# One stacked f32r matmul for the low-rank update at the end of a two-layer attention and FFN kernel

## The chip, the core and the metric

The kernel runs on one core of a Trainium2 chip. Times are device microseconds of one execution of the program; runs of one kernel are compared by their median. The core has five engines with their own instruction streams: TensorE (PE in the profile, its weight loads PEld), VectorE (DVE), ScalarE (ACT), GpSimd (POOL) and SyncE (SP), which here only sends DMAs. They wait for each other through semaphores.

## The reference, cut to what matters

Two layers, each a cross-attention and an FFN with a residual, on x of 8 x 128 tokens by 512. The change lies in the last FFN, FFN1:

```python
H = einsum('btd,od->bto', x, W) + b
z = einsum('btd,dr->btr', x, A)                      # rank 32
...                                                  # logits from H[:, :, :8] and z, softmax, top-2 mask: weights
p_mix = einsum('bte,er->btr', weights_full, LiMEs)   # weights_full: the same for both tokens of a pair
delta = einsum('btr,ro->bto', z * p_mix, Bmat) * scaling
return H + delta
```

`x` in these lines is the layer-normed x; the result is added to x.

## The kernel before

Engine programs are written out by hand: each engine has one function with its instructions in order, and `wait_ge(semaphore, count)` where it must wait. There is no scheduler. The 1024 tokens are 8 blocks of 128 (NB = 8), or two halves of 512 columns. x stands in SBUF as 8 blocks of 128x512, tokens on partitions.

Large matrix products use split operands: a value v is kept as hi = v rounded to f32r and lo = v - hi, also f32r. `product` (lines 433 to 435) then issues three f32r matmuls for one product, hi by hi, hi by lo and lo by hi, into the same PSUM bank. Small products use plain f32.

The end of the program, FFN1, runs so:

- SP loads W and A early. When the last scores are done it sends five small loads (line 420): B's matrix `b_mat` (32x512), `limes`, `pick`, `b_bc` and `z_bias`, all counted on `ffn1_loaded`. GpSimd's `add_b` (line 1096), which adds the bias b to x, VectorE's `evac_z` (line 1468) and TensorE's small product (line 804) wait for the count of all five.
- TensorE makes z and the eight blocks of H (`z_half`, `big_h`); VectorE adds each H block to x (`add_h`, line 1344). In between VectorE works through the routing, a chain of small operations on 128x32 values (lines 1480 to 1526): maximum, GpSimd's all-reduce of it (line 1193), scaling, two exponentials on ScalarE (lines 1068 and 1070), mask and normalisation. Three `add_h` stand inside this chain and wait for TensorE's H blocks.
- TensorE transposes the weights (line 812), VectorE copies them to `wT` (line 1529), TensorE multiplies by `limes` (line 815), which gives p_mix for the token pairs in PSUM, and VectorE computes `zp` = 0.5 z p_mix (line 1535) in two halves, 32 partitions by 512 tokens each, f32.
- For each block TensorE multiplies `zp` by `b_mat` (line 820, f32, 32 contraction rows, 512 columns) into one of two PSUM banks, in turn. VectorE adds the bank to x (line 1541, `f1.done`), and SP stores the block (line 423, 256 KB). Matmul b waits for the add of block b - 2, whose bank it takes.

ScalarE has no work in FFN1 besides the two exponentials once the last normalised block is split; GpSimd none after the all-reduce.

Of the kernel before, what the change touches and what calls it, by code (L numbers as in the profile page):

```python
# [28 lines left out]
P = 128  # L29
# [158 lines left out]
class Ffn1Sems:  # L188


    def __init__(self, sem, prefix):
        self.z = sem(f"{prefix}_z")
        self.z_evac = sem(f"{prefix}_z_evac")
        self.small = sem(f"{prefix}_small")
        self.dve = sem(f"{prefix}_dve")
        self.allmax = sem(f"{prefix}_allmax")
        self.exp = sem(f"{prefix}_exp")
        self.w = sem(f"{prefix}_w")
        self.wT = sem(f"{prefix}_wT")
        self.wT_evac = sem(f"{prefix}_wT_evac")  # L200
        self.pmix = sem(f"{prefix}_pmix")
        self.zp = sem(f"{prefix}_zp")
        self.H = sem(f"{prefix}_H")
        self.H_added = sem(f"{prefix}_H_added")
        self.delta = sem(f"{prefix}_delta")
        self.done = sem(f"{prefix}_done")
        self.b_added = sem(f"{prefix}_b_added")


def build_program(nc, A, out):  # L210
# [16 lines left out]
    with ExitStack() as ctx:  # L227
        def sb(name, shape, dt=F32, stack=ctx):
            return stack.enter_context(nc.sbuf_tensor(name, shape, dt))
# [52 lines left out]
        with ExitStack() as st:  # L282

            ZH = RANK + NE
            zT = sb("zT", [ZH, TOK], stack=st)
            zp = sb("zp", [RANK, TOK], stack=st)
            wT = sb("wT", [NE, HALF], stack=st)
            b_mat = sb("b_mat", [RANK, HID], stack=st)
            limes = sb("limes", [NE, RANK], stack=st)
            pick = sb("pick", [ZH, 2 * NE], stack=st)  # L290
            z_bias = sb("z_bias", [ZH, 1], stack=st)
            b_bc = sb("b_bc", [P, HID], stack=st)

            AC = HALF // P
            hd = sb("hd", [P, 2, AC, NE], stack=st)
            absmax = sb("absmax", [P, 2], stack=st)
            allmax = sb("allmax", [P, 2], stack=st)
            lg = [sb(f"lg{i}", [P, AC, NE], stack=st) for i in range(8)]
            row = [sb(f"row{i}", [P, AC], stack=st) for i in range(6)]
            top8b = sb("top8b", [P, AC, 8], stack=st)  # L300

        work = ctx.enter_context(nc.psum_tensor("work", [P, 4, 512], F32))
        pt = ctx.enter_context(nc.psum_tensor("pt", [P, 2, 512], F32))
# [70 lines left out]
        @block.sync  # L374
        def _(sp):
            def load(raw, src, loaded, lo_done, n):

                sp.wait_ge(lo_done, n)
                sp.dma_start(raw, src).then_inc(loaded, 16)


            sp.dma_start(kv_raw[:, 0:768], A["l0_kv"][0]).then_inc(kv_loaded, 16)
            for k in range(KT):
                sp.dma_start(qT[:, k, :], A["ctxT"][:, k, :]).then_inc(c_loaded[k], 16)
            sp.dma_start(x[:, 0:4, :], A["x"][0:4].rearrange("b t d -> t b d")).then_inc(x_loaded[0], 16)
            sp.dma_start(ident[:, :], A["ident"]).then_inc(const_loaded, 16)
            sp.dma_start(gate_raw[:, :, :], A["gate"]).then_inc(const_loaded, 16)
            sp.dma_start(q_raw[:, 0:1536], A["l0_q"][0]).then_inc(q_loaded, 16)
            sp.dma_start(x[:, 4:8, :], A["x"][4:8].rearrange("b t d -> t b d")).then_inc(x_loaded[1], 16)
            sp.dma_start(o_raw[:, 0:1536], A["l0_o"][0]).then_inc(o_loaded, 16)  # L390
            sp.dma_start(bo_bc[:, :], A["bo"]).then_inc(bo_loaded, 16)
            with sp.Fori(1, L0.kv_heads) as it:
                load(kv_raw[:, 0:768], A["l0_kv"][it], kv_loaded, kv_lo_done, it)
                load(q_raw[:, 0:1536], A["l0_q"][it], q_loaded, q_lo_done, it)
                load(o_raw[:, 0:1536], A["l0_o"][it], o_loaded, o_lo_done, it)
            load(kv_raw[:, 0:1024], A["fc1"], kv_loaded, kv_lo_done, FC1)
            load(q_raw[:, 0:512], A["expert"], q_loaded, q_lo_done, EXPERT)
            load(o_raw[:, 0:1024], A["fc2"], o_loaded, o_lo_done, FC2)

            sp.wait_ge(S0.y_done, L0.kv_heads * NB)  # L400
            sp.wait_ge(S0.o_lo_done, L0.kv_heads * NB)
            sp.dma_start(gamma[:, :], A["gamma"]).then_inc(ffn0_loaded, 16)
            sp.dma_start(beta[:, :], A["beta"]).then_inc(ffn0_loaded, 16)
            load(q_raw[:, :], A["up"][0], q_loaded, q_lo_done, UP)
            load(o_raw[:, :], A["down"][0], o_loaded, o_lo_done, DOWN)
            load(q_raw[:, :], A["up"][1], q_loaded, q_lo_done, UP + 1)
            load(kv_raw[:, 0:1030], A["l1_kv"][0], kv_loaded, kv_lo_done, L1.kv0)
            load(o_raw[:, :], A["down"][1], o_loaded, o_lo_done, DOWN + 1)
            load(q_raw[:, :], A["l1_q"][0], q_loaded, q_lo_done, L1.q0)
            load(o_raw[:, :], A["l1_o"][0], o_loaded, o_lo_done, L1.o0)  # L410
            with sp.Fori(1, L1.kv_heads) as it:
                load(kv_raw[:, 0:1030], A["l1_kv"][it], kv_loaded, kv_lo_done, it + L1.kv0)
                load(q_raw[:, :], A["l1_q"][it], q_loaded, q_lo_done, it + L1.q0)
                load(o_raw[:, :], A["l1_o"][it], o_loaded, o_lo_done, it + L1.o0)
            load(kv_raw[:, 0:KT * ZH], A["A"], kv_loaded, kv_lo_done, F1_A)
            load(q_raw[:, :], A["W"], q_loaded, q_lo_done, F1_W)

            sp.wait_ge(S1.scores_done, L1.kv_heads * NB)
            for dst, src in ((b_mat, "Bmat"), (limes, "LiMEs"), (pick, "pick"), (b_bc, "b"), (z_bias, "z_bias")):
                sp.dma_start(dst[:, :], A[src]).then_inc(ffn1_loaded, 16)  # L420
            for b in range(NB):
                sp.wait_ge(f1.done, b + 1)
                sp.dma_start(out[b], x[:, b, :]).then_inc(out_stored, 16)
            sp.wait_ge(out_stored, 16 * NB)
# [3 lines left out]
        def _(pe):  # L428
# [367 lines left out]
            z_half(1)  # L796
            big_h(4)

            pe.wait_ge(ffn1_loaded, 80)
            pe.wait_ge(f1.z_evac, 2)  # L800
            pe.wait_ge(S1.y_added, L1.kv_heads * NB)
            small = pt[:, 0, 0:2 * AC * NE].rearrange("p (a c e) -> p a c e", a=2, c=AC)
# [10 lines left out]
            mm.then_inc(f1.wT, 1)  # L813
            pe.wait_ge(f1.wT_evac, 1)
            pe.matmul(yb[0:RANK, :], limes[:, :], wT[:, :], start=True, stop=True).then_inc(f1.pmix, 1)
            for b in range(NB):
                pe.wait_ge(f1.zp, 1 if b < 4 else 2)
                if b >= 2:
                    pe.wait_ge(f1.done, b - 1)
                pe.matmul(d2[b % 2], zp[:, b * P:(b + 1) * P], b_mat[:, :], start=True, stop=True)\  # L820
                    .then_inc(f1.delta, 1)


# [1 line left out]
        def _(act):  # L825
# [238 lines left out]
            norm_hi(N[3], 6)  # L1064
            norm_hi(N[3], 7)

            act.wait_ge(f1.dve, 10)
            act.activation(lg[2][:, :, :], lg[1][:, :, :], ACT.Exp).then_inc(f1.exp, 1)
            act.wait_ge(f1.dve, 13 + AC + 1)
            act.activation(lg[4][:, :, :], lg[3][:, :, :], ACT.Exp, scale=-2.0).then_inc(f1.exp, 1)  # L1070


        @block.gpsimd
        def _(pool):
# [16 lines left out]

            def add_b(b):

                pool.wait_ge(ffn1_loaded, 80)
                pool.wait_ge(N[3].xn, b + 1)
                pool.tensor_tensor(x[:, b, :], x[:, b, :], b_bc[:, :], ALU.add).then_inc(f1.b_added, 1)

# [93 lines left out]
                add_b(b)  # L1191
            pool.wait_ge(f1.dve, 1)
            pool.partition_all_reduce(allmax[:, :], absmax[:, :], P, RMAX).then_inc(f1.allmax, 1)


        @block.vector
        def _(dve):
# [266 lines left out]

            def evac_z(half):
                dve.wait_ge(f1.z, half + 1)
                dve.wait_ge(ffn1_loaded, 80)
                dve.tensor_scalar(zT[:, half * HALF:(half + 1) * HALF], work[0:ZH, L1.last_bank["z", half], :],
                                  z_bias[:, :], None, ALU.add).then_inc(f1.z_evac, 1)

# [60 lines left out]
            for half in range(2):  # L1531

                pairs = slice(half * HALF // 2, (half + 1) * HALF // 2)
                of_pairs = lambda t: t[0:RANK, :].rearrange("p (a two) -> p a two", two=2)[:, pairs, :]
                dve.scalar_tensor_tensor(out=of_pairs(zp), in0=of_pairs(zT), scalar=0.5,
                                         in1=yb[0:RANK, pairs].unsqueeze(2).broadcast_to([RANK, HALF // 2, 2]),
                                         op0=ALU.mult, op1=ALU.mult).then_inc(f1.zp, 1)
            for b in range(NB):
                dve.wait_ge(f1.delta, b + 1)
                dve.wait_ge(f1.H_added, b + 1)  # L1540
# [66 lines left out]
```

## Time and profile before

| | us |
|---|---|
| median of 3 runs (lowest to highest) | 1207.34 (1207.11 to 1208.05) |
| the profiled execution's own time | 1206.82 |
| its span in the profile | 1205.0 |
| busy: TensorE | 1159.5 (96%) |
| busy: VectorE | 556.8 (46%) |
| busy: ScalarE | 506.0 (42%) |
| busy: GpSimd | 371.0 (31%) |
| the last stretch, 1188.0 to 1201.8: TensorE busy | 13.78 |
| the last stretch, 1188.0 to 1201.8: VectorE busy | 5.36 |

The span is the time from the first to the last recorded event of one execution; the time of a run holds some 2 us more. All positions below are microseconds from the span's start. "Busy" is the time in which an engine has an instruction in work; matmuls overlap, and their ends are modelled, so the distance between two starts says more than one duration. The granted clock (PEclk) is TensorE's clock as a share of 2.4 GHz.

### The profile page before, as it was taken

To read this page: it belongs to the slowest core of one execution; us is meant where nothing else is said; L and a number is where in the kernel's file an instruction comes from. 1 tells how busy PE (TensorE), PEld (TensorE's weight loads), DVE (VectorE), ACT (ScalarE), POOL (GpSimd) and SP (SyncE) were. 2 spreads that over 40 slices of the span, in tenths; PEclk is the share of its full clock that TensorE was granted. 3 is DMA by queue.
4 is the path that set the end of the run, shared out by engine and by line. 5 is a ranking of instruction groups with operands and counts; after the bars stand their busy time and mean duration, and the time that the engine had idled before them with its cause. 6 is when DMAs were issued, how large, how long until landed. Compare 5 with 4: busy or idle time off the path is not lost.

```text
span 1205.0 us, 15331 instructions
## 1 busy us (share of the span) xinstructions
PE 1159.5 (96%) x5582; PEld 916.4 (76%) x5582; DVE 556.8 (46%) x1011; ACT 506.0 (42%) x1377; POOL 371.0 (31%) x249
## 2 busy tenths in 40 slices
PE   5999999999999999996999999999999999999998
PEld 3777777777777768874888888888888888888774
DVE  4355346246237753258552533435243352433654
ACT  4365256247246624233452624435253351623620
POOL 3043034024024255455440502405032240412440
PEclk9999999999999999998999999999999999999997
DMA  7010001000000031200110100102001020100001
GB/s 255 1 40 27 1 26 39 0 26 26 0 18 1 1 117 58 88 35 1 36 53 1 52 35 35 52 0 87 1 35 52 2 85 0 38 35 1 12 1 70
DMA packets 10325, 43.42 MB, mean 36 GB/s; under 512 B 1301, under 2 KB 1557, under 8 KB 7605
## 3 DMA queue, kind: packets, MB, share of 16 engines
q1 hardware_dynamic: 10292, 42.99, 10.2%
q8 instruction: 20, 0.33, 0.1%
q14 instruction: 13, 0.10, 0.0%
HBM read 40.89 MB, written 2.10 MB: 36 GB/s over the span
## 4 chain that ended last, share of the span: by engine, by line
PE 85%; DVE 6%; ACT 4%; issue 3%; POOL 2%; DMA 0%; DVEq 0%; ACTq 0%; POOLq 0%
PE work L433 15%; PE work L435 15%; PE work L434 15%; PE work L494 7%; PE yb L433 5%; PE yb L435 4%; PE yb L434 4%; PE pt L504 3%; PE ov L435 3%; PE ov L433 3%; PE ov L434 3%; PE pt L435 3%; PE pt L434 3%; PE pt L433 3%; ACT prob L919 1%
## 5 line engine op out<-in xcount | busy, mean ns | idle before, releaser
L1089 POOL TENSOR_TENSOR prob<-prob,exp_rcp 128x512 f32<-128x512 f32 (+1 forms) x96 | 127.3, 1327 | 626.8 <-DVE exp_rcp L1264 626.8
L433 PE MATMUL work<-xT_hi,q_hi 128*128 128x512 f32 (+1 forms) x448 | 181.5, 405 | 4.8 <-DVE xT_lo L1349 4.8
L919 ACT ACTIVATE prob<-work,neg_max 128x128 f32<-128x128 f32 (+1 forms) x384 | 149.6, 408 | 74.4 <-DVE neg_max L1287 73.0
L435 PE MATMUL work<-xT_hi,q_lo 128*128 128x512 f32 (+1 forms) x448 | 177.8, 397 | 0.0
L434 PE MATMUL work<-xT_lo,q_hi 128*128 128x512 f32 (+1 forms) x448 | 177.7, 397 | 0.0
L494 PE MATMUL work<-kT,qT 128*128 128x128 f32 (+1 forms) x768 | 128.2, 310 | 1.1 <-DVE qT L1201 0.9
L494 PEld LDWEIGHTS work<-kT,qT 128*128 128x128 f32 (+1 forms) x768 | 114.1, 191 | 14.4 <-issue 1.7
L871 ACT ACTIVATE pT_hi<-pt 128x512 fp32r<-128x512 f32 x128 | 73.9, 603 | 109.1 <-PE pt L504 109.1
L1317 DVE TENSOR_TENSOR oT_lo<-ov,oT_hi 32x128 fp32r<-32x128 f32 (+2 forms) x160 | 67.3, 421 | 102.9 <-ACT oT_hi L877 101.6
L433 PE MATMUL yb<-o_hi,oT_hi 128*128 128x512 f32 x224 | 93.9, 419 | 10.4 <-DVE oT_lo L1317 10.4
L433 PEld LDWEIGHTS work<-xT_hi,q_hi 128*128 128x128 f32 (+1 forms) x448 | 81.4, 182 | 26.8 <-DVE xT_lo L1349 5.3
L1287 DVE TENSOR_REDUCE neg_max<-work 128x4 f32<-128x512 f32 (+1 forms) x96 | 83.3, 867 | 39.4 <-PE work L494 37.0
L435 PEld LDWEIGHTS work<-xT_hi,q_lo 128*128 128x128 f32 (+1 forms) x448 | 81.3, 181 | 23.5
L1310 DVE TENSOR_TENSOR pT_lo<-pt,pT_hi 128x512 fp32r<-128x512 f32 x128 | 85.3, 687 | 27.3 <-ACT pT_hi L871 26.7
L434 PEld LDWEIGHTS work<-xT_lo,q_hi 128*128 128x128 f32 (+1 forms) x448 | 81.5, 182 | 21.5
L877 ACT ACTIVATE oT_hi<-ov 32x128 fp32r<-32x128 f32 (+2 forms) x160 | 60.3, 377 | 83.9 <-PE ov L435 82.8
L433 PE MATMUL work<-cT_hi,kv_hi 128*128 128x512 f32 (+1 forms) x192 | 77.8, 405 | 12.6 <-POOL kv_lo L1077 12.6
L434 PE MATMUL yb<-o_lo,oT_hi 128*128 128x512 f32 x224 | 88.7, 396 | 0.0
L435 PE MATMUL yb<-o_hi,oT_lo 128*128 128x512 f32 x224 | 88.6, 396 | 0.0
L919 ACT ACTIVATION_READ_ACCUMULATOR prob<-work,neg_max 128x1 f32 x384 | 81.1, 211 | 0.0
L1077 POOL TENSOR_TENSOR o_lo<-o_raw,o_hi 128x2048 fp32r<-128x2048 f32 (+2 forms) x15 | 62.3, 4151 | 51.8 <-ACT o_hi L831 51.8
L434 PE MATMUL work<-cT_lo,kv_hi 128*128 128x512 f32 (+1 forms) x192 | 77.3, 403 | 0.0
(182 smaller groups left out, 2109.1 us busy)
## 6 DMA issues: line engine op xcount, KB each, us to landing
q_raw<-in_l_q SPq DMA_DIRECT2D x8, 1024.0 KB, 4.7
o_raw<-in_l_o SPq DMA_DIRECT2D x8, 1024.0 KB, 4.7
kv_raw<-in_l_kv SPq DMA_DIRECT2D x8, 515.0 KB, 3.3
q_raw<-in_l_q SPq DMA_DIRECT2D x4, 768.0 KB, 4.3
o_raw<-in_l_o SPq DMA_DIRECT2D x4, 768.0 KB, 4.2
qT<-in_ctxT SPq DMA_DIRECT2D x4, 512.0 KB, 6.8
x<-in_x SPq DMA_DIRECT2D x2, 1024.0 KB, 12.1
q_raw<-in_up SPq DMA_DIRECT2D x2, 1024.0 KB, 6.3
```

The lines of the kernel that those rows point to most:

```text
L433: pe.matmul(dst, l_hi, r_hi, start=first and k == 0, stop=False)
L434: pe.matmul(dst, l_hi, r_lo, start=False, stop=False)
L435: mm = pe.matmul(dst, l_lo, r_hi, start=False, stop=last and k == n - 1)
L494: mm = pe.matmul(dst[:, g, :], qT[0:L.hd, g, b * P:(b + 1) * P], kT[0:L.hd, b * L.keys:(b + 1) * L.keys], start=True, stop=True)
L871: act.activation(pT_hi[:, c, :], pt[:, c, :], ACT.Copy).then_inc(S.pt_hi_done, 1)
L877: copy = act.activation(o_buf(L, 0, b)[dst], ov_heads[src], ACT.Copy)
L919: e = act.activation(prob[:, i % 2, g * L.keys:(g + 1) * L.keys], s[:, g, :], ACT.Exp, bias=neg_max[:, i % 2, g:g + 1], accum_out=exp_sum[ ...
L1077: pool.tensor_tensor(lo[0:rows, 0:n], raw[0:rows, 0:n], hi[0:rows, 0:n].bitcast(F32), ALU.subtract)\
L1089: pool.tensor_tensor(p, p, exp_rcp[:, b % 2, :].unsqueeze(2).broadcast_to([P, G, L.keys]), ALU.mult)\
L1287: dve.tensor_reduce(neg_max[:, b % 2, :], s, AX.X, ALU.max, negate=True).then_inc(S.max_done, 1)
L1310: dve.tensor_tensor(pT_lo[:, c, :], pt[:, c, :], pT_hi[:, c, :].bitcast(F32), ALU.subtract)\
L1317: lower = dve.tensor_tensor(o_buf(L, 1, b)[dst], ov_heads[src], o_buf(L, 0, b)[dst].bitcast(F32), ALU.subtract)
```

## The change

The f32 matmul of line 820 becomes one f32r matmul with 96 contraction rows. `zp3` holds three pieces of 32 partitions: hi of `zp` (HI), lo of `zp` (LO), and hi of `zp` again (AGAIN). `b3` holds against them hi of B, hi of B, and lo of B. One matmul of 96 rows sums the three products hi by hi, lo by hi and hi by lo.

- SP loads B three times, into the three pieces of `b_raw`, after the other four loads; all who wait for `ffn1_loaded` now wait for seven loads.
- ScalarE rounds all of `b_raw` (96x512) into `b3`, ahead of the first exponential. GpSimd, after the all-reduce, puts B minus its rounded value into the piece AGAIN of `b3`.
- For each half of `zp` ScalarE makes HI and AGAIN (32x512 each), and VectorE makes LO. Both halves' LO stand ahead of the first add in VectorE's order.
- TensorE's matmul waits for LO and AGAIN of its half.

```diff
             sp.wait_ge(S1.scores_done, L1.kv_heads * NB)
-            for dst, src in ((b_mat, "Bmat"), (limes, "LiMEs"), (pick, "pick"), (b_bc, "b"), (z_bias, "z_bias")):
+            for dst, src in ((limes, "LiMEs"), (pick, "pick"), (b_bc, "b"), (z_bias, "z_bias")):
                 sp.dma_start(dst[:, :], A[src]).then_inc(ffn1_loaded, 16)
+            for rows in (HI, LO, AGAIN):
+                sp.dma_start(b_raw[rows, :], A["Bmat"]).then_inc(ffn1_loaded, 16)
...
-            pe.wait_ge(ffn1_loaded, 80)
+            pe.wait_ge(ffn1_loaded, 7 * 16)
...
+            pe.wait_ge(f1.b_lo, 1)
             for b in range(NB):
-                pe.wait_ge(f1.zp, 1 if b < 4 else 2)
+                pe.wait_ge(f1.zp_again, 1 if b < 4 else 2)
+                pe.wait_ge(f1.zp_lo, 1 if b < 4 else 2)
                 if b >= 2:
                     pe.wait_ge(f1.done, b - 1)
-                pe.matmul(d2[b % 2], zp[:, b * P:(b + 1) * P], b_mat[:, :], start=True, stop=True)\
+                pe.matmul(d2[b % 2], zp3[:, b * P:(b + 1) * P], b3[:, :], start=True, stop=True)\
                     .then_inc(f1.delta, 1)
...
+            act.wait_ge(ffn1_loaded, 7 * 16)
+            act.activation(b3[:, :], b_raw[:, :], ACT.Copy).then_inc(f1.b_hi, 1)
             act.wait_ge(f1.dve, 10)
             act.activation(lg[2][:, :, :], lg[1][:, :, :], ACT.Exp).then_inc(f1.exp, 1)
             act.wait_ge(f1.dve, 13 + AC + 1)
             act.activation(lg[4][:, :, :], lg[3][:, :, :], ACT.Exp, scale=-2.0).then_inc(f1.exp, 1)
+
+            for half in range(2):
+                act.wait_ge(f1.zp, half + 1)
+                at = slice(half * HALF, (half + 1) * HALF)
+                act.activation(zp3[HI, at], zp[:, at], ACT.Copy).then_inc(f1.zp_hi, 1)
+                act.activation(zp3[AGAIN, at], zp[:, at], ACT.Copy).then_inc(f1.zp_again, 1)
...
             pool.wait_ge(f1.dve, 1)
             pool.partition_all_reduce(allmax[:, :], absmax[:, :], P, RMAX).then_inc(f1.allmax, 1)
+            pool.wait_ge(f1.allmax, 1)
+            pool.wait_ge(f1.b_hi, 1)
+            pool.tensor_tensor(b3[AGAIN, :], b_raw[AGAIN, :], b3[AGAIN, :].bitcast(F32), ALU.subtract)\
+                .then_inc(f1.b_lo, 1)
...
+            for half in range(2):
+                dve.wait_ge(f1.zp_hi, half + 1)
+                at = slice(half * HALF, (half + 1) * HALF)
+                dve.tensor_tensor(zp3[LO, at], zp[:, at], zp3[HI, at].bitcast(F32), ALU.subtract)\
+                    .then_inc(f1.zp_lo, 1)
             for b in range(NB):
                 dve.wait_ge(f1.delta, b + 1)
                 dve.wait_ge(f1.H_added, b + 1)
```

## Rows read from the trace of the kernel before

**Rows 1.** The chain of waits, the tail: start, length, what.

```profile
1187.96 0.04 issue
1188.01 1.83 PE ov L820 x2
1189.84 1.71 PE pt L820 x2
...
1201.80 0.02 issue
1201.83 0.69 DVE x L1541
```

**Rows 2.** Windows: length, busy time of PE, PEld, DVE, ACT, POOL, granted clock, DMA share, GB/s.

```profile
1184.80:1188.00 3.20, 1.51 (x7) 0.29 (x4) 2.00 (x4) 0.00 (x0) 0.00 (x0) 1.00 0.00 0
1188.00:1201.80 13.80, 13.78 (x16) 4.65 (x16) 5.36 (x8) 0.00 (x0) 0.00 (x0) 0.51 0.31 117
...
1192.00:1194.00 2.00, 2.00 (x4) 0.62 (x2) 0.96 (x2) 0.00 (x0) 0.00 (x0) 0.50 0.42 159
```

**Rows 3.** Timeline of SP, the first and last of five loads: start, length.

```profile
1138.60 0.34 SPq L420 DMA_DIRECT2D b_mat<-in_Bmat  x1
...
1140.12 0.36 SPq L420 DMA_DIRECT2D z_bias<-in_z_bias  x1
```

**Rows 4.** DMA issues: size of one, median us to landing.

```profile
out<-x SPq DMA_DIRECT2D x8, 256.0 KB, 2.0
```

**Rows 5.** Timeline of FFN1: start, length, in brackets idle time before and releaser.

```profile
1145.33 1.30 POOL L1096 TENSOR_TENSOR x<-x,b_bc 128x512 f32<-128x512 f32 x1
...
1145.39 1.25 DVE L1337 SCALAR_TENSOR_TENSOR minus_mean<-mean_var,rstd 128x1 f32<-128x1 f32 x1 [0.49 <-POOL rstd L1129]
...
1150.99 0.55 POOL L1129 TENSOR_TENSOR rstd<-var_eps,minus_half 128x1 f32<-128x1 f32 x1 [4.37 <-DVE var_eps L1332]
...
1177.05 0.17 DVE L1495 TENSOR_SCALAR row<-allmax 128x2 f32<-128x2 f32 x1 [0.42 <-POOL allmax L1193]
...
1177.93 0.25 DVE L1499 SCALAR_TENSOR_TENSOR lg<-hd,row,lg 128x32 f32<-128x32 f32 x1
...
1178.88 0.23 ACT L1068 ACTIVATE lg<-lg 128x32 f32<-128x32 f32 x1 [11.42 <-DVE lg L1504]
...
1179.33 0.69 DVE L1344 TENSOR_TENSOR x<-x,work 128x512 f32<-128x512 f32 x1 [0.49 <-PE work L435]
...
1182.13 0.69 DVE L1344 TENSOR_TENSOR x<-x,work 128x512 f32<-128x512 f32 x1 [0.54 <-PE work L435]
...
1184.87 0.69 DVE L1344 TENSOR_TENSOR x<-x,work 128x512 f32<-128x512 f32 x1 [0.49 <-PE work L435]
...
1187.28 1.27 DVE L1535 SCALAR_TENSOR_TENSOR zp<-zT,yb 32x512 f32<-32x512 f32 x2 [1.13 <-PE yb L815]
```

**Rows 6.** Single lines: ns of one (min, median, max), first and last start.

```profile
L1022 ACT ACTIVATE h_hi<-h_f x16: 622/623/633, 460.8 to 522.0; 128x512 fp32r<-128x512 f32 x16
...
L1407 DVE TENSOR_TENSOR h_lo<-h_f,h_hi x16: 693/1112/1410, 461.5 to 522.7; 128x512 fp32r<-128x512 f32 x16
...
L1337 DVE SCALAR_TENSOR_TENSOR minus_mean<-mean_var,rstd x8: 148/472/1245, 1121.7 to 1163.1; 128x1 f32<-128x1 f32 x8
...
L1535 DVE SCALAR_TENSOR_TENSOR zp<-zT,yb x2: 669/672/674, 1187.3 to 1187.9; 32x512 f32<-32x512 f32 x2
```

**Rows 7.** Timeline of ScalarE: two copies in a row.

```profile
1142.55 0.61 ACT L982 ACTIVATE xT_hi<-work 128x512 fp32r<-128x512 f32 x1
1143.03 0.62 ACT L871 ACTIVATE pT_hi<-pt 128x512 fp32r<-128x512 f32 x1
```

**Rows 8.** Timeline of TensorE: f32r products at the start, and one in FFN1.

```profile
12.65 0.74 PE L433 MATMUL work<-cT_hi,kv_hi 128*96 128x512 f32 x1 [12.65 <-POOL kv_lo L1077]
13.19 0.63 PE L434 MATMUL work<-cT_lo,kv_hi 128*96 128x512 f32 x1
...
1176.17 0.50 PE L433 MATMUL work<-q_hi,xT_hi 128*128 128x512 f32 x1
```

More of the change, by code:

```diff
@@ L202, in __init__ @@
         self.zp = sem(f"{prefix}_zp")
+        self.zp_hi = sem(f"{prefix}_zp_hi")
+        self.zp_again = sem(f"{prefix}_zp_again")
+        self.zp_lo = sem(f"{prefix}_zp_lo")
+        self.b_hi = sem(f"{prefix}_b_hi")
+        self.b_lo = sem(f"{prefix}_b_lo")
         self.H = sem(f"{prefix}_H")
@@ L287, in build_program @@
             wT = sb("wT", [NE, HALF], stack=st)
-            b_mat = sb("b_mat", [RANK, HID], stack=st)
+            b_raw = sb("b_raw", [3 * RANK, HID], stack=st)
             limes = sb("limes", [NE, RANK], stack=st)
@@ L300, in build_program @@
             top8b = sb("top8b", [P, AC, 8], stack=st)
+            HI, LO, AGAIN = slice(0, RANK), slice(RANK, 2 * RANK), slice(2 * RANK, 3 * RANK)
+            b3 = sb("b3", [3 * RANK, HID], F32R, st)
+            zp3 = sb("zp3", [3 * RANK, TOK], F32R, st)
         work = ctx.enter_context(nc.psum_tensor("work", [P, 4, 512], F32))
@@ L1092, in add_b @@
             def add_b(b):
-                pool.wait_ge(ffn1_loaded, 80)
+                pool.wait_ge(ffn1_loaded, 7 * 16)
                 pool.wait_ge(N[3].xn, b + 1)
@@ L1466, in evac_z @@
                 dve.wait_ge(f1.z, half + 1)
-                dve.wait_ge(ffn1_loaded, 80)
+                dve.wait_ge(ffn1_loaded, 7 * 16)
                 dve.tensor_scalar(zT[:, half * HALF:(half + 1) * HALF], work[0:ZH, L1.last_bank["z", half], :],
```

## The prediction

> **What bounds the kernel now.** The page's shares come first: TensorE is busy 96% of the span. Then the chain of waits for the last 25 us, because everything that the change computes is used in FFN1's last step. Until 1184.8 us the chain is TensorE's H products, back to back. From there the engines take turns (the last H add, the copy `wT`, the p_mix product, the first `zp`), and then come one piece of 1.83 and seven of 1.71 us: the matmuls of line 820, f32, two records each [rows 1]. The last add of line 1541 starts 0.03 us behind the last of them. In the windows view the stretch from 1188.0 to 1201.8 has TensorE busy 13.78 of 13.80 us and VectorE 5.36 [rows 2]: this stage is bound by the f32 matmul. The granted clock there is 0.51, TensorE's lower level, 1.2 GHz; in the 3.2 us ahead of it, still at 1.00, TensorE was busy 1.51 us [rows 2]. 1.71 us for 512 columns is four passes at 1.2 GHz (4 x 512 / 1200 = 1.71). Behind the last add (1201.83 + 0.69 = 1202.52) the last store and its landing fill 2.48 us, to the span's end at 1205.0.
>
> So the gain must come from the 14.5 us between 1188.0 and 1202.5. What comes out behind the 1.71 us is the add, eight times 0.69 us, and the trip between the two engines.
>
> **The loads.** SP sends seven where it sent five, limes first and B's three copies last. Five take from 1138.60 to 1140.48, about 0.4 each [rows 3], so the last goes out about 0.8 us later than before, near 1140.9. The trace doesn't show their landing one by one; a store of 256 KB landed in 2.0 us [rows 4], so I put the full count at 1143 to 1143.5. Everybody waits for the full count. The first to ask is GpSimd's `add_b`, which began at 1145.33 [rows 5]: cover of 2 us. Were it gone, the next `rstd` behind `add_b` would be late, but that waits 4.37 us for VectorE anyway [rows 5]. Cost 0.
>
> **B's split.** ScalarE's copy into `b3`, 0.62 us by line 1022 [rows 6], falls into the 11.42 us that ScalarE waits before the first exponential [rows 5]. Cost 0. GpSimd's subtraction starts with VectorE's line 1495, which the same all-reduce releases at 1177.05 [rows 5]; its nearest row is `add_b`, 1.30 us at 128x512 [rows 5], so it ends near 1178.37. GpSimd has nothing behind it, and the matmuls ask for the result 11 us later. But it can hold up VectorE: line 1337, 128x1 with two SBUF inputs, takes 0.15 us at best and took 1.25 beside `add_b`, until that ended [rows 5, 6]. In the logits chain line 1499 has two SBUF inputs and ran from 1177.93 to 1178.18 [rows 5]; it would end some 0.25 us later. Further on VectorE waits for TensorE three times, 0.49, 0.54 and 0.49 us, each ahead of an `add_h` [rows 5]: the first of these gaps absorbs it. Were the whole chain held from line 1495 on, 1.3 us late, the three gaps with 1.52 us take that as well. Cost 0; upper bound 0.1.
>
> The Trainium skill ("SBUF — State Buffer", Who interferes with whom) speaks against this placement: a VectorE instruction with two SBUF inputs and a GpSimd instruction that reads SBUF shut each other out for the whole instruction. The trace agrees (1.25 us in place of 0.15 [rows 5, 6]), and by the rule the sum stays as it is, because the gaps are there.
>
> **The new steps between `zp` and the first matmul** lie on the path. The two `zp` start 0.60 us apart (1.27 us for the pair, 0.67 for one [rows 5, 6]); the first ends at 1187.95. A release from VectorE to TensorE costs 0.05, from TensorE to VectorE 0.03 [rows 1]; I use 0.03 to 0.06 for all. No row has ScalarE copying 32x512 out of SBUF; line 1022 at 128x512 takes 0.62 us [rows 6], and two copies in a row start 0.48 us apart [rows 7], of which I make 0.50. ScalarE's order is HI and AGAIN of half 0, then HI and AGAIN of half 1:
> - HI0 1187.99 to 1188.61, AGAIN0 to 1189.11, HI1 1188.99 to 1189.61, AGAIN1 to 1190.11.
> - VectorE's LO0 needs HI0: from 1188.64, 0.69 us by the fastest of line 1407, also with two SBUF inputs [rows 6] (GpSimd is idle), to 1189.33. LO1 needs HI1: from 1189.64.
> - The first matmul needs AGAIN0 and LO0: 1189.39, where it was 1188.01. 1.38 us are given back here.
> - Both LO stand ahead of all adds in VectorE's order. The first add starts 0.60 behind LO1's start, at 1190.24.
>
> Bounds: with copies 0.27 us apart the first add would come 0.45 us earlier; with no overlap (0.62 apart) 0.25 later.
>
> **The matmul.** 512 columns as before, 96 rows instead of 32, f32r, one pass. The nearest rows are f32r products at the kernel's start: the first after a wait, its weight load open, took 0.74 us, and the next ended 0.43 behind it, which is 512 columns at 1.2 GHz [rows 8]. At 2.4 GHz the first after a wait took 0.50 [rows 8]. I take 0.74: TensorE has then had nothing to do since 1187.3, and in the stage before 13.8 us of unbroken work left the clock where it was [rows 2].
>
> The Trainium skill ("TensorE: Matmul & The Clock Gate", Part 1) says that sustained activity releases the clock; in this stage the trace disagrees (13.78 of 13.80 us busy at 0.51 [rows 2]). By the rule the matmuls could come back to 2.4 GHz, which is the first rival.
>
> **The eight blocks.** Matmul b+2 waits for add b, so a buffer goes round in 0.69 (add) + 0.06 + 0.74 (matmul) + 0.03 = 1.52 us, with two buffers in turn; VectorE alone would need 2 x 0.60. Matmuls 0 and 1 are there by 1190.13 and 1190.56. The adds start at 1190.24 and 1190.84, 1191.76 and 1192.36, 1193.28 and 1193.88, 1194.80 and 1195.40; the last ends at 1196.09. The stores follow 0.76 us apart on average. At one store per 1.71 us the sixteen DMA engines were 0.42 busy for 159 GB/s [rows 2]: 379 GB/s if full, 0.69 us for 256 KB, just under 0.76. SP's 0.4 us an issue fits as well. So the 2.48 us behind the last add stay.
>
> **Sum.** From the first matmul's start to the last add's start it was 13.82 us and becomes 6.01; the start is 1.38 later: 7.81 - 1.38 = 6.43 us less, a span of 1198.57 against 1205.0. The profiled execution took 1206.82 us, 1.82 more than its span: 1200.4 for it. It lies 0.5 below the median of the runs, 1207.34; against that I forecast 1200.9 us.
>
> **Rivals.**
> - *TensorE returns to 2.4 GHz.* A round is 0.69 + 0.06 + 0.50 + 0.03 = 1.28 us and the last add ends at 1190.24 + 0.60 + 3 x 1.28 + 0.69 = 1195.37, 0.72 earlier: 1200.2 us. For it: after the first matmuls at 1.2 GHz the kernel's products did reach 2.4. Against it: the stage before at 0.51, and TensorE idle half the time. Chance 0.15.
> - *The stores become the bound.* The 0.69 us is extrapolated from one store per 1.71 us. At 1.0 us each the first goes out at 1190.97, the eighth is through 8 us later and lands 1.2 us after (2.0 less its own 0.8): 1200.2 for the span, 1.6 worse, 1202.5 us. It decides from 0.76 us a store on. Chance 0.13.
> - *The lead-in is longer than summed*, by a slower copy across partitions or a late release; up to 1 us, 1201.9 us. Chance 0.08.
> - *The change doesn't do what it says: the stacked matmul costs what the f32 one did.* For it: no row shows an f32r operand put together by two engines in 32-row pieces. Against it: all f32r rows at the start and before the tail [rows 8]. TensorE would start 1.38 us later and need 1.71 a block: 1208.7 us, slower; with every weight load open, 1.83 a block, 1209.6. It decides from (1202.52 - 0.72 - 1189.39) / 8 = 1.55 us a block on. Chance 0.04.
>
> **How the numbers follow.** A measurement of this kernel tells about 0.2%, 2.4 us, from no change. The sum has chance 0.60, with 1200.3 to 1201.6 as its own range; with the first three rivals, all under 1204.9, that is 0.96 for faster. The f32 price lies on the edge of 0.2%: same 0.02, slower 0.02. The range goes from the first rival with the copies at their lower bound (1199.7) to the stores' rival (1202.6).
>
> **What would show it.** Right: one matmul record a block, 0.6 to 0.75 us; the first at 1189.4; ScalarE's four copies between 1188.0 and 1190.1; adds from 1190.2 on, starting 0.6 and 0.9 us apart in turn; granted clock 0.5; the last add's end near 1196.1 and 2.5 us behind it. Wrong: adds that wait over 1 us for TensorE; adds an even 0.60 apart (then the matmul is cheaper than 0.74); a store that lands more than 2.5 us behind its add; a first `zp` later than 1187.3, with line 1526 ending past 1184.9 (GpSimd's subtraction).

## The result and the profile after

The median went from 1207.22 us (1206.34 to 1208.05, 4 runs) to 1198.66 us (1198.15 to 1199.13, 4 runs): a ratio of 0.9933, 95% interval 0.992 to 0.9945. The forecast was 1200.9 us, with 1199.7 as the lower end of the range. The change saved 8.56 us by the medians. The profiled execution took 1199.13 us with a span of 1197.0, against 1205.0 before: 8.0 us less where 6.43 were forecast.

The chain of waits of the changed kernel, from the last operation of the routing on, answers to [rows 1] (start, length, what):

```profile
1181.36 1.06 DVE lg L1551
1182.42 0.04 issue
1182.47 0.61 PE pt L823 x4
1183.08 0.02 issue
1183.10 0.69 DVE wT L1554
...
1184.92 0.69 DVE zp L1560
1185.63 0.64 ACT zp L1090
1186.29 0.69 DVE zp L1566
1186.98 0.14 issue
1187.12 0.77 PE ov L833
1187.88 0.44 PE pt L833
1188.32 0.68 DVE x L1571
1189.00 0.14 issue
1189.14 0.78 PE ov L833
...
1193.82 0.68 DVE x L1571
```

TensorE's pieces of 1.83 and 1.71 us [rows 1] are gone. The matmul now takes 0.77 us and takes turns with the adds, as forecast. But look at the left column: the first `zp` starts at 1184.92, and it started at 1187.28 before [rows 5]. From there to the end of the span it is 12.08 us (1197.0 - 1184.92), 17.72 before (1205.0 - 1187.28) and 11.29 by the forecast. So the part that the prediction worked out gave 5.64 us, less than forecast, and the other 2.36 us came from the part ahead of it, where the prediction put every cost at nothing.

The windows of the changed kernel, answering to [rows 2] with the same columns, show where TensorE stood:

```profile
1184.80:1188.00 3.20, 0.96 (x3) 0.50 (x2) 2.36 (x4) 2.30 (x4) 0.00 (x0) 0.62 0.00 0
1188.00:1194.50 6.50, 4.39 (x7) 1.73 (x6) 5.41 (x9) 0.21 (x1) 0.00 (x0) 0.50 0.64 241
```

The clock stays at 0.50 through the loop, 1.2 GHz; VectorE is busy 5.41 of 6.50 us, TensorE 4.39.

**Where the 2.36 us come from.** GpSimd's timeline in the kernel before, its first tensor operation and its last instruction (in brackets the idle time ahead of it and what ended it):

```profile
10.79 1.80 POOL L1077 TENSOR_TENSOR kv_lo<-kv_raw,kv_hi 128x768 fp32r<-128x768 f32 x1 [9.97 <-issue]
...
1176.64 0.38 POOL L1193 PARTITION_ALL_REDUCE allmax<-absmax  x1 [7.74 <-DVE hd L1481]
```

GpSimd's timeline in the changed kernel:

```profile
4.79 1.81 POOL L1098 TENSOR_TENSOR kv_lo<-kv_raw,kv_hi 128x768 fp32r<-128x768 f32 x1 [3.97 <-ACT kv_hi L844]
...
1173.81 0.38 POOL L1214 PARTITION_ALL_REDUCE allmax<-absmax  x1 [7.76 <-DVE hd L1506]
1181.09 1.28 POOL L1217 TENSOR_TENSOR b<-b_raw,b 32x512 fp32r<-32x512 f32 x1 [6.90 <-issue]
```

Two things moved that the prediction had not touched. At the start, `kv_lo` begins 6.0 us earlier: before, it waited 9.97 us for nothing that the profile shows ("issue"); now it waits for ScalarE's `kv_hi`, as the code says it should. The first matmul had waited for this `kv_lo`, at 12.65 us [rows 8]; now it waits for VectorE's `cT_lo`, so that only 3.16 of the 6.0 us reach it. TensorE's timeline in the changed kernel:

```profile
9.49 0.71 PE L444 MATMUL work<-cT_hi,kv_hi 128*96 128x512 f32 x1 [9.49 <-DVE cT_lo L1380]
```

Of the 3.16 us, 2.83 are still there when the all-reduce starts (1176.64 - 1173.81). At the end, the same "issue" wait turned up in front of the new subtraction: it starts 6.90 us behind the all-reduce, not at once. There it met line 1551 (VectorE):

```profile
1181.15 0.18 DVE L1550 RECIPROCAL row<-row 128x4 f32<-128x4 f32 x1
1181.36 1.05 DVE L1551 TENSOR_TENSOR lg<-lg,row 128x32 f32<-128x32 f32 x1
1182.33 0.67 DVE L1369 TENSOR_TENSOR x<-x,work 128x512 f32<-128x512 f32 x1
...
1187.59 0.68 DVE L1566 TENSOR_TENSOR zp<-zp 32x512 fp32r<-32x512 f32 x1 [0.62 <-ACT zp L1090]
1188.30 0.69 DVE L1571 TENSOR_TENSOR x<-x,ov 128x512 f32<-128x512 f32 x1
1188.91 0.68 DVE L1571 TENSOR_TENSOR x<-x,pt 128x512 f32<-128x512 f32 x1
1189.94 0.69 DVE L1571 TENSOR_TENSOR x<-x,ov 128x512 f32<-128x512 f32 x1 [0.35 <-PE ov L833]
```

Line 1551 took 1.05 us beside the subtraction; it takes 0.19 without it (below). It is the last step ahead of the transposes. The H add behind it had waited 0.49 us for TensorE before (1184.87 in [rows 5]); this gap took a part of the 0.86 us and is gone, and the rest reached the path, on which `wT` now follows the transposes. From the all-reduce to the first `zp` it is 11.11 us now and was 10.64, so 0.47 us were lost. The three stretches make up the span's 8.00 us: 2.83 - 0.47 + 5.64.

### The profile page after: what moved, and what is told of

Read it like the earlier page. It is cut to its first block, busy times and chain, and to the rows that moved or that the text cites. A ratio compares the mean times of both kernels' runs of the same rounds, so it can differ in the third digit from the quotient of the medians.

```text
span 1197.0 us, 15330 instructions
## 1 busy us (share of the span) xinstructions
PE 1150.0 (96%) x5574; PEld 913.0 (76%) x5574; DVE 559.0 (47%) x1013; ACT 508.2 (42%) x1382; POOL 371.2 (31%) x250
## 4 chain that ended last, share of the span: by engine, by line
PE 85%; DVE 7%; ACT 4%; issue 2%; POOL 2%; DMA 0%; DVEq 0%; SPq 0%; ACTq 0%
PE work L444 15%; PE work L446 15%; PE work L445 15%; PE work L505 7%; PE yb L444 5%; PE yb L446 4%; PE yb L445 4%; PE pt L515 3%; PE ov L446 3%; PE ov L444 3%; PE ov L445 3%; PE pt L446 3%; PE pt L445 3%; PE pt L444 3%; ACT prob L932 1%
## 5 line engine op out<-in xcount | busy, mean ns | idle before, releaser
L446 PE MATMUL work<-cT_hi,kv_lo 128*128 128x512 f32 (+1 forms) x192 | 76.7, 400 | 0.0
```

The lines of the kernel that those rows point to most:

```text
L446: mm = pe.matmul(dst, l_lo, r_hi, start=False, stop=last and k == n - 1)
```

## The experiments

**Theory.** GpSimd pays some 7 to 10 us, without an instruction in the profile, whenever it goes from one kind of work (tensor operations) to the other (the all-reduce) or back, and what it did last in one execution is what it starts the next one with. Before, each execution ended with the all-reduce, so the next one's start paid. The subtraction moved the payment into the tail, where most of it is hidden. **Rivals**: the early start belongs to something else in the new program; or the tail gained more than read.

First, one instruction alone, in the kernel before (`before_tensor_op_last`). The output of `spare` is used by nobody:

```diff
             pool.partition_all_reduce(allmax[:, :], absmax[:, :], P, RMAX).then_inc(f1.allmax, 1)
+            pool.tensor_tensor(spare[:, :], minus_half[:, :], minus_half[:, :], ALU.add)
```

> The kernel before, with one 128x1 tensor operation on GpSimd added behind the all-reduce; nobody waits for it. Theory (code kept from one execution to the next): GpSimd loads other code when it goes from the all-reduce back to a tensor operation. In the kernel before that load falls into the start of the next execution, where the first tensor operation comes at 10.8 us though its input is there at 4.6; with the added operation it falls into the tail, beside other work. So the first tensor operation comes at about 4.8 us, the first matmul at about 9.5 instead of 12.65, and the time is 2.6 to 3.1 us lower, about 1204.4. Rival (the earlier start comes from the changed loads or the changed program of the other engines): first matmul at 12.6, time 1207.2.

1203.1 us, ratio 0.9967 (0.9955 to 0.9978), with nothing of the change in it: 3.8 us under the kernel before as measured beside it (1206.94), more than the 2.6 to 3.1 expected. GpSimd's timeline of this kernel:

```profile
4.72 1.80 POOL L1078 TENSOR_TENSOR kv_lo<-kv_raw,kv_hi 128x768 fp32r<-128x768 f32 x1 [3.90 <-ACT kv_hi L832]
...
1179.32 0.18 POOL L1195 TENSOR_TENSOR spare<-minus_half 128x1 f32<-128x1 f32 x1 [7.00 <-issue]
```

An instruction of 0.18 us at the very end brings the first tensor operation from 10.79 to 4.72: an effect ahead of its cause, if one looks at one execution alone.

Then the reverse: the change with its subtraction moved ahead of the all-reduce, so that the all-reduce is last again (`after_all_reduce_last`):

```diff
-            pool.wait_ge(f1.dve, 1)
-            pool.partition_all_reduce(allmax[:, :], absmax[:, :], P, RMAX).then_inc(f1.allmax, 1)
-            pool.wait_ge(f1.allmax, 1)
+            pool.wait_ge(f1.b_added, NB)
             pool.wait_ge(f1.b_hi, 1)
             pool.tensor_tensor(b3[AGAIN, :], ...).then_inc(f1.b_lo, 1)
+            pool.wait_ge(f1.b_lo, 1)
+            pool.wait_ge(f1.dve, 1)
+            pool.partition_all_reduce(allmax[:, :], absmax[:, :], P, RMAX).then_inc(f1.allmax, 1)
```

> The changed kernel with B's subtraction moved ahead of the all-reduce, so that the all-reduce is GpSimd's last operation again, as before the change. Theory: the first tensor operation is late again (10.8 us) and the first matmul at about 12.6: 2.9 us lost; the subtraction no longer runs beside the last of the logits chain, whose last operation takes 0.19 instead of 1.05 us: 0.5 gained. Span about 1199.4, time about 1201.1. Rival (earlier start from anything else in the change): first matmul stays at 9.5, span 1196.5, time 1198.2.

1201.08 us, ratio 0.9955 (0.9942 to 0.9969). The instructions are those of the change; only their order differs. This is the kernel that the prediction had in mind, and its time lies inside the forecast's range. That it comes within 0.2 us of the forecast is in part luck: from the first `zp` to the end it is 12.12 us, so 5.60 were won there and not 6.43, and 0.41 us more came ahead of the all-reduce (1176.64 - 1176.23) without a reason that the trace shows. GpSimd's timeline:

```profile
11.29 1.79 POOL L1098 TENSOR_TENSOR kv_lo<-kv_raw,kv_hi 128x768 fp32r<-128x768 f32 x1 [10.47 <-issue]
...
1168.46 1.28 POOL L1215 TENSOR_TENSOR b<-b_raw,b 32x512 fp32r<-32x512 f32 x1
1176.23 0.38 POOL L1219 PARTITION_ALL_REDUCE allmax<-absmax  x1 [6.48 <-DVE hd L1507]
```

With the small tensor operation behind that (`after_sub_early_tensor_last`), the pause stands where nobody waits for it:

```diff
             pool.partition_all_reduce(allmax[:, :], absmax[:, :], P, RMAX).then_inc(f1.allmax, 1)
+            pool.tensor_tensor(spare[:, :], minus_half[:, :], minus_half[:, :], ALU.add)
```

> As the kernel with the subtraction ahead of the all-reduce, with one 128x1 tensor operation on GpSimd behind it. Theory: the early start comes back (first matmul at 9.5) and the last operation of the logits chain stays at 0.19 us: span about 1196.5, time about 1198.2, 0.5 under the changed kernel. The all-reduce may come up to 0.6 us later, because the load of its code starts behind the subtraction; the gaps ahead of the H adds take that. Rival (the late subtraction didn't cost the path anything): 1198.7.

1197.63 us, ratio 0.9923 (0.9909 to 0.9936): 3.45 us less than with the all-reduce last, on the same chip. GpSimd's timeline:

```profile
4.92 1.80 POOL L1099 TENSOR_TENSOR kv_lo<-kv_raw,kv_hi 128x768 fp32r<-128x768 f32 x1 [4.09 <-ACT kv_hi L845]
...
1180.55 0.18 POOL L1221 TENSOR_TENSOR spare<-minus_half 128x1 f32<-128x1 f32 x1 [6.74 <-issue]
```

VectorE's last logits operation, no longer beside the subtraction:

```profile
1180.90 0.19 DVE L1554 TENSOR_TENSOR lg<-lg,row 128x32 f32<-128x32 f32 x1
```

From the all-reduce to the first `zp` it is 10.56 us, against 11.11 in the change, so the late subtraction's cost is gone. The times alone can't show this half microsecond: the intervals of the two ratios overlap.

The sharpest test puts an all-reduce of a constant first in the execution, once in the kernel before, once in the change:

```diff
             pool.wait_ge(pool_set, 1)
+            pool.partition_all_reduce(spare[:, :], minus_half[:, :], P, RMAX)
```

> The kernel before, with a 128x1 all-reduce of a constant as GpSimd's first real work, ahead of the first tensor operation; its result is used by nobody. If the pause at the start belongs to a change of kind against what GpSimd did last, in the execution before (an all-reduce), the new all-reduce starts at once, before 2 us, and the pause stands behind it: the first tensor operation at 11 to 12 us, the time within 1 us of 1207. Rival: the first such instruction of an execution pays, whatever came last: the all-reduce itself starts near 11 us, and the tensor operation follows at once (12 us) or after a second pause (18 us or later, time 1209 or more).

> The changed kernel with the same all-reduce of a constant first. It ends with a tensor operation (the subtraction). If a change of kind costs the pause, the new all-reduce itself is paused (it starts near 8 to 11 us instead of 1) and so is the first tensor operation behind it: that starts at 15 us or later in place of 4.8, and the time grows by 6 us or more, to 1204 or beyond, slower than with an all-reduce last (1201). Rival: one pause at an execution's start at most: the tensor operation at about 11 us, 1201 to 1202 us.

GpSimd's first work in `before_all_reduce_first`, whose executions end with an all-reduce:

```profile
0.95 0.37 POOL L1134 PARTITION_ALL_REDUCE spare<-minus_half  x1
11.62 1.79 POOL L1078 TENSOR_TENSOR kv_lo<-kv_raw,kv_hi 128x768 fp32r<-128x768 f32 x1 [10.29 <-issue]
```

And in `after_all_reduce_first`, whose executions end with a tensor operation:

```profile
10.02 0.48 POOL L1155 PARTITION_ALL_REDUCE spare<-minus_half  x1 [9.19 <-issue]
20.30 1.79 POOL L1099 TENSOR_TENSOR kv_lo<-kv_raw,kv_hi 128x768 fp32r<-128x768 f32 x1 [9.80 <-issue]
```

The same instruction at the same place starts at 0.95 or at 10.02 us, by what the program ends with. The rival of one fixed pause falls: the second kernel pays twice. No run puts another program between two executions, so whether the pause depends on what the execution before ended with, or on something set when the program is loaded, isn't separated. Their times were 1202.64 us (ratio 0.9961, 0.9947 to 0.9975) and 1207.32 (1.0007, 0.9997 to 1.0016). The second is 8.7 us slower than the change, as the theory wants; but the first, forecast within 1 us of 1207, was over 4 us faster. Compared by the starts of ScalarE's weight splits, it gains evenly over the middle stages, 3.3 us between 61 and 1119 us. The only other difference is the tile `spare`, declared here among the early tiles, which moves all later ones in SBUF. So (`before_tile_moved`) the tile alone, used by nothing:

```diff
         minus_half = sb("minus_half", [P, 1])
+        spare = sb("spare", [P, 1])
```

> The kernel before with one 128x1 SBUF tile declared behind the constant minus_half and used by nothing, so that all tiles declared later lie a little further on; no instruction is added or changed. If the place of the tiles in SBUF is what made the middle of the kernel with the all-reduce first quicker (0.3% per stage, 3.3 us from 41 to 1121 us), the same shows here: about 1203.5 us, first tensor operation still at 11 us. Rival: the extra instruction on GpSimd or the conditions of that run did it: 1207 us.

1201.91 us, ratio 0.996 (0.9947 to 0.9974), with `kv_lo` still at 10.61 us. ScalarE's timeline, an early and a late weight split, in the kernel before:

```profile
61.31 1.50 ACT L831 ACTIVATE o_hi<-o_raw 128x1536 fp32r<-128x1536 f32 x1
...
1102.36 1.91 ACT L831 ACTIVATE o_hi<-o_raw 128x2048 fp32r<-128x2048 f32 x1
```

and with the tile:

```profile
60.32 1.49 ACT L832 ACTIVATE o_hi<-o_raw 128x1536 fp32r<-128x1536 f32 x1
...
1098.55 1.91 ACT L832 ACTIVATE o_hi<-o_raw 128x2048 fp32r<-128x2048 f32 x1
```

1041.05 us between the two become 1038.23, without one instruction added. The same two rows of the changed kernel are 1041.1 apart, so this has no part in the change's gain; it had confounded the two all-reduce runs. From the first matmul to the routing's all-reduce it is 1162.97 to 1164.62 us in the twelve kernels without the early tile and 1160.14 to 1161.16 in the four with it. The first of these ranges is also how far single traces differ there, so a start read from one trace, as the 2.83 us were, is good to about 1 us. The tile's 5.1 us are not all from the middle: from the first `zp` to the end it is 16.35 us with the tile alone and 17.72 before (see the clock, below).

**The tail.** Three runs take its terms apart. Each matmul with a PSUM bank of its own, so that none waits for an add (`after_eight_banks`):

```diff
-        d2 = [ov[:, :], pt[:, 1, :]]
+        d2 = [ov[:, :], pt[:, 1, :], pt[:, 0, :], yb[:, :]] + [work[:, k, :] for k in range(4)]
...
+            pe.wait_ge(f1.H_added, NB)
...
-                if b >= 2:
-                    pe.wait_ge(f1.done, b - 1)
```

> The changed kernel with a PSUM bank of its own for each of the eight matmuls, so that no matmul waits for an add. Theory (behind the lead-in the round of add, release and matmul over two banks sets the pace, 1.64 us for two blocks): the adds follow 0.60 us apart, the last ends 1.2 to 1.3 us earlier, span about 1195.8, time about 1197.4. Rival (the stores are the bound from about 0.7 us apart on): adds 0.60 apart, but the last store lands later behind its add than 2.5 us, and the span falls by less than 0.7.

1196.72 us, ratio 0.9917 (0.9903 to 0.993); the profiled execution, with 1198.2 us, was the slowest of its five. The adds start 0.60 apart, but from the first `zp` to the end only 0.76 us are won (11.32 against 12.08). Its windows show why (the last two columns are the DMA engines' busy share and GB/s):

```profile
1190.00:1192.00 2.00, 0.68 (x2) 0.00 (x0) 2.00 (x4) 0.00 (x0) 0.00 (x0) 0.50 1.03 380
1192.00:1194.00 2.00, 0.00 (x0) 0.00 (x0) 0.94 (x2) 0.00 (x0) 0.00 (x0) 0.50 1.02 379
```

The stores are the bound now: 256 KB at 380 GB/s are 0.69 us each, against 0.60 for an add, and the end comes 3.06 us behind the last add instead of 2.50.

The second half's low piece behind two adds (`after_low_behind_two_adds`):

```diff
-            for half in range(2):
+            def zp_low(half):
...
+            zp_low(0)
             for b in range(NB):
+                if b == 2:
+                    zp_low(1)
```

> The changed kernel with one move in VectorE's order: the second half's low piece of zp stands behind the first two adds instead of ahead of all adds. If the lead-in was lengthened by the copies' 0.65 us spacing acting through the second LO, the first add comes 0.71 us after the first LO's end plus one matmul, that is about 0.38 us earlier (1187.9 instead of 1188.3); the second pair of adds then waits for the LO, so of the 0.38 some 0.2 remain at the end: about 1198.4 us against 1198.7. Rival: what delays the first add is the matmul's own release, and it stays where it is: 1198.7 or, with the LO now between the adds, up to 0.5 us later.

1198.52 us, ratio 0.9926 (0.9912 to 0.994). The first add came 3.00 us behind the first `zp`, in place of 3.38: the 0.38 of the theory. But the third came 2.03 us behind the first, in place of 1.64, and all was given back: zp to end 12.11 us. Here a piece of 0.7 us in VectorE's order costs the same in either place.

ScalarE's copies in another order, both HI first (`after_high_copies_first`):

```diff
-            for half in range(2):
-                ... HI of half; AGAIN of half
+            for piece, made in ((HI, f1.zp_hi), (AGAIN, f1.zp_again)):
+                for half in range(2):
+                    ... piece of half
```

> The changed kernel with ScalarE's four copies in another order: both HI copies (the same 32 partitions, other columns) first, then both AGAIN copies. If the 0.65 us from copy to copy come from the step to other partitions, HI0 and HI1 start about 0.5 us apart, and the two AGAIN copies too, with 0.65 only between HI1 and AGAIN0. Rival: a copy of 32x512 out of SBUF into the next takes 0.65 us from start to start in any order. In either case the first matmul now waits for the third copy: it starts 2.0 us (rival) or 1.8 us (theory) behind the first copy in place of 1.49, and the first add moves by about 0.1 us: 1198.3 to 1199.0 us, no difference that can be told by the time.

1198.76 us, ratio 0.9928 (0.9914 to 0.9942), no difference. ScalarE's timeline, from three overlapping stretches, so that a row may hold two copies:

```profile
1186.38 1.28 ACT L1091 ACTIVATE zp<-zp 32x512 fp32r<-32x512 f32 x2
1187.03 1.15 ACT L1091 ACTIVATE zp<-zp 32x512 fp32r<-32x512 f32 x2
1187.57 0.61 ACT L1091 ACTIVATE zp<-zp 32x512 fp32r<-32x512 f32 x1
```

From HI to AGAIN (other partitions) it is 0.65 us, from AGAIN to AGAIN 0.54. The theory's step between partitions fits, but the HI pair, 0.60 apart, waited for `zp`; one free pair at 0.54 is thin evidence. This kernel shows something else by chance. Its late subtraction runs beside line 1549, a 128x4 `tensor_scalar` with one SBUF input, and holds it for 1.27 us, where it takes 0.17 in the changed kernel: not only operations with two SBUF inputs are held up.

**The clock.** Filler products into an unused bank keep TensorE at work ahead of the last loop, in the kernel before (`before_fillers_f32`) and in `after_sub_early_tensor_last` (`sub_early_fillers`, with nine in place of the second three):

```diff
             mm.then_inc(f1.wT, 1)
+            fill(3)      # n times pe.matmul(pt[:, 0, :], q_hi[:, 0:P], xT_hi[:, 0, 0:HALF], ...)
             pe.wait_ge(f1.wT_evac, 1)
             pe.matmul(yb[0:RANK, :], limes[:, :], wT[:, :], ...).then_inc(f1.pmix, 1)
+            fill(3)
```

> The kernel before, with three f32r products into an unused bank behind the transposes of the weights and three more behind the p_mix product, so that TensorE does not stand idle ahead of the f32 matmuls; nothing else is changed. If the clock falls to its lower level because of the idle pieces between 1184.8 and 1188.0, and stays there only because it had fallen, the f32 matmuls take 0.85 us a block in place of 1.71: some 6.8 us less, about 1200 us, granted clock near 1.0 in the last stretch. Rival: the clock falls whatever stands ahead, by something in the f32 matmuls with 32 rows themselves: 1.71 us a block, 1206.9 us, granted clock 0.5 again.

> The kernel with the early subtraction and the tensor operation last, with three filler products behind the transposes of the weights and nine behind the p_mix product. If idle pieces ahead of the stacked matmuls are what puts TensorE at 1.2 GHz, the matmuls take 0.50 us from the open weight load in place of 0.76, a round for two blocks 1.37 in place of 1.64: 0.8 us over three rounds, 1196.8 us against 1197.6. Rival: the clock falls all the same between the matmuls, since TensorE waits half of the time: 1197.6; if the fillers themselves run at 1.2 GHz, nine of them take 3.9 us and push the first matmul up to 1 us later, 1198.6.

The first gave 1204.43 us, ratio 0.9978 (0.9969 to 0.9987), between the two theories. Windows of its last loop:

```profile
1188.00:1191.00 3.00, 2.99 (x7) 0.99 (x7) 2.00 (x4) 0.00 (x0) 0.00 (x0) 1.00 0.04 14
...
1192.00:1199.50 7.50, 7.42 (x9) 2.46 (x8) 2.79 (x5) 0.00 (x0) 0.00 (x0) 0.50 0.46 173
```

The f32 matmuls start at the upper level, and the clock falls while TensorE is busy: for 2.99 of the 3.00 us shown, and for all of the next one, in which the mean clock is 0.73. So each theory is right in part. Nor do the idle pieces alone decide where the loop begins, for without any filler `before_tile_moved` begins its loop, at 1184.09, at 2.4 GHz too:

```profile
1184.00:1186.00 2.00, 1.92 (x4) 0.66 (x4) 1.31 (x3) 0.00 (x0) 0.00 (x0) 1.00 0.00 0
1186.00:1188.00 2.00, 1.99 (x4) 0.91 (x4) 0.69 (x1) 0.00 (x0) 0.00 (x0) 0.54 0.50 186
```

What takes the clock down stays open, and with it how much of the fillers' gain in this kernel (15.24 us from the first `zp` to the end, 17.72 before) comes from the filling. The second gave 1196.49 us, ratio 0.9913 (0.99 to 0.9927). TensorE's timeline:

```profile
1186.92 0.47 PE L840 MATMUL ov<-b,zp 96*128 96x512 f32 x1 [1.33 <-DVE x L1580]
...
1188.27 0.47 PE L840 MATMUL ov<-b,zp 96*128 96x512 f32 x1 [0.28 <-DVE x L1580]
...
1189.60 0.77 PE L840 MATMUL ov<-b,zp 96*128 96x512 f32 x1 [0.27 <-DVE x L1580]
```

0.47 us a matmul until the clock falls, 0.77 from then on; zp to end 11.51 us against 12.11 (1196.1 - 1183.99) without fillers. The intervals of the two ratios overlap, so this rests on the traces. All three changed kernels with fillers begin their loop with 0.47 us; of the eight without, only `after_all_reduce_first` does, and only for its first matmul.

**Together.** `all_moves_together` is `after_eight_banks` with the subtraction early, the tensor operation last and the second low piece behind two adds; `all_moves_and_fillers` adds the fillers.

> Four moves together: the subtraction ahead of the all-reduce, a 128x1 tensor operation on GpSimd behind it, a bank for each of the eight matmuls, the second low piece behind two adds. If the parts add up: 1197.6 us (first two moves) less about 0.8 (no round trip to the adds, as read from zp to the end), less up to 0.4 (stores start earlier and set the end): 1196.4 to 1196.8 us. Rival: the stores are the bound already in the eight banks' kernel and give nothing more for an earlier first add: 1196.9 to 1197.3.

> The four moves of the kernel with all moves, and the filler products (three behind the transposes of the weights, nine behind the p_mix product). If the eight stores set the end once the round trip is gone, a faster matmul helps by the first matmul alone, 0.27 us: first add at about 2.8 us behind the first zp's start, end 8.5 us behind the first add, some 1195.9 to 1196.8 us, no better than the early subtraction with fillers (1196.5) by more than 0.5. Rival: the tail is still bound by the matmuls and adds, and fillers give the 1.1 us here too that they gave there: 1196.0 or less, with adds 0.60 us apart and the last store landing 2.5 us behind the last add.

1197.11 us (0.9915, 0.9901 to 0.9928) and 1197.12 us (0.9919, 0.9905 to 0.9934). The parts don't add up: zp to end is 11.60 and 11.35 us, neither under the 11.32 of `after_eight_banks`, where the stores are the bound. The first time is the one that its rival names; the second is no better than the fillers alone, as its theory says, but lies above the 1195.9 to 1196.8 us given there. The last, `fillers_tile_moved`, is `sub_early_fillers` with its tile declared among the early ones:

```diff
         minus_half = sb("minus_half", [P, 1])
+        spare = sb("spare", [P, 1])
...
-            spare = sb("spare", [P, 1], stack=st)
```

> The kernel with the early subtraction, the tensor operation last and the fillers, with its 128x1 tile declared behind the constant minus_half instead of behind FFN1's tiles. If the place of the tiles is worth 3.3 us: 1193 us in place of 1196.5, the gain spread evenly over the stages from 40 to 1120 us. Rival: no difference, 1196.5.

1194.17 us, ratio 0.9895 (0.9879 to 0.991): the best of all, 4.5 us under the change. The place of the tiles gave 2.3 us of the 3.3 expected.

## Why the prediction was wrong

The direction was right, the mechanism of the loop too; the time fell below the range. By its own steps:

- **"everything that the change computes is used in FFN1's last step"** failed. This sentence closed the search: only the tail was read. Its data are used there, but with GpSimd's last instruction the start of the executions changes too. The 9.97 us "issue" in front of GpSimd's first tensor operation stood in the trace before; the prediction quoted the matmul that waited for it [rows 8] and did not ask what it was. Worth 2.83 us of the span in the two traces; 3.45 us of the time in the pair of runs that differ in one instruction.
- **B's split.** "GpSimd's subtraction starts with VectorE's line 1495", at "Cost 0; upper bound 0.1", failed by the same mechanism: it started 6.90 us behind the all-reduce, where only the last of the three gaps was left and did not absorb all of it, and cost 0.47 us. That a GpSimd operation holds up a VectorE operation with two SBUF inputs was right: 1.05 us in place of 0.19. The rule of the Trainium skill weighed there ("SBUF — State Buffer", Who interferes with whom) holds; the start was wrong.
- **The new steps between `zp` and the first matmul** were mis-sized: copies 0.65 us apart, not 0.50, so the second LO started 2.67 us behind the first `zp` instead of 2.36, and the first add 0.71 behind that instead of 0.60. Together 0.42 us. The bound "with no overlap (0.62 apart) 0.25 later" was in the text and nearly it.
- **The matmul** was right: 0.77 us against 0.74, at 1.2 GHz.
- **The eight blocks.** A round took 1.64 us, not 1.52: the matmul starts 0.14 us behind the add that releases it, not 0.06, and the rest is 0.03 of matmul. Three rounds, 0.36 us. The first stacked matmul, which follows a low piece of `zp` and no add, also starts 0.14 us behind it (1186.98 to 1187.12), while line 820 started 0.04 behind its `zp` [rows 1], so the 0.14 do not come from the freeing of a PSUM bank. Where they come from was not tried.
- **The loads, the stores, the end** were right: `add_b` comes as much earlier as everything else does (1142.47 against 1145.33 [rows 5]), the span ends 2.50 us behind the last add (2.48).

So the tail gave 5.64 us instead of 6.43 (0.42 and 0.36 less), the late subtraction took 0.47, and the start gave 2.83.

**The rivals.** TensorE did not return to 2.4 GHz; with fillers ahead of it six of the eight matmuls ran there, worth 0.60 us of the 0.72 claimed. The stores were not the bound at a round of 1.64 us, but are at 0.60 an add. The longer lead-in came, at 0.42 us. The stacked matmul is one pass.

## What to carry to other kernels

Ask of an engine's last instruction what the next execution finds: a long "issue" in front of an engine's first real work may be a cost that can be moved, as here on GpSimd by a 128x1 operation at the end. Before you write "cost 0" for an instruction on GpSimd, look whether the one ahead of it is of the other kind. And when a tile or an instruction is added, compare the two traces stage by stage before you credit the time to the edit: with a tile that nobody used the time fell by 5.1 us, over half of what this change brought, and not in one stage only.

## What the runs showed of the hardware

- Going from the all-reduce to a tensor operation on GpSimd took 6.7 to 7.6 us in the tail, without an instruction in the profile. The other way, in the six kernels with the early subtraction the all-reduce came 6.42 to 6.50 us behind it and 0.09 to 0.10 behind its data (`hd`), against 0.01 elsewhere, so the pause seems about as long. At the start, where the inputs load, it was 9.2 us to an all-reduce and 9.8 to 10.5 us to a tensor operation. The Trainium skill ("GPSIMD Engine Reference", 2.1 Instruction dispatch) tells of a load of "approximately 6 µs" at the first call to freshly loaded code, "with no visible profile instruction". The size in the tail is near that; no row here shows that it is a load of code, and that the state outlives the execution is inferred from the kernels' starts.
- The place of the tiles in SBUF changed the middle stages by 0.3% (1041.05 to 1038.23 us) at the same instructions. Which tile matters was not tried, and why stays open.
- TensorE fell to 1.2 GHz within the unbroken f32 loop (`before_fillers_f32`, 2.99 of 3.00 us busy), and not only after idle time.
- A GpSimd subtraction held a 128x32 VectorE operation with two SBUF inputs for 1.05 us in place of 0.19, and a 128x4 one with one SBUF input for 1.27 in place of 0.17.
- The copies on ScalarE from SBUF to SBUF (32x512, 0.63 us each) started 0.65 us apart when each wrote other partitions than the one before; 128x512 copies out of PSUM had started 0.48 apart [rows 7].
